# A fifth early group in a graph kernel's second pass, and row slots released by the product

### What is the reference?

```python
# layer 0: a gated message per edge, summed by target node
edge_input = concat([x[src], edge_attr], -1)              # 96 + 32
messages = gelu(edge_input @ mW1 + mb1) @ mW2 + mb2
gates = sigmoid(gelu(edge_input @ gW1 + gb1) @ gW2 + gb2)
aggregated = segment_sum(messages * gates, dst, 6250)
update = gelu(concat([x, aggregated], -1) @ uW1 + ub1) @ uW2 + ub2
x = layernorm(x + layernorm(x + update) * ln_g + ln_b)
# layer 1: a graph convolution
deg = segment_sum(edge_weight, dst, 6250) + 1
msg = (x @ W)[src] * dinv[src] * edge_weight * dinv[dst]  # dinv = 1 / sqrt(deg)
out = segment_sum(msg, dst, 6250) + self_loops + b
x = layernorm(x + out)
```

### What was edited?

Group 12 becomes a fifth early group, with its early part in turn 5. It was dense; group 27, which was gathered, becomes dense, so 48 dense groups stay. Of the 50 gathered groups (early ones among them) five are now fetched ahead of the full node table and 45 after it; they were four and 46. A row slot of pass 2 is released when TensorE's product has read it, no longer when VectorE has added the sums. The early columns no longer lie at equal steps, so VectorE's setup handles each early group by an instruction of its own. The buffer of early rows holds two groups, used in turn. Small tiles move into scratch regions.

```diff
@@ -28,11 +28,11 @@
 HH = -(-NB // 2)
 HW = HH * WD
 TW = TG * WD
-EARLY = (3, 5, 7, 9)
-RUNS = ((0, 1), (10, 1), (12, 7), (20, 3), (24, 1), (26, 1), (28, 1), (30, 1), (32, 1), (34, 1), (36, 1),
-        (39, 2), (42, 1), (44, 1), (46, 1), (48, 1), (50, 1), (52, 1), (54, 1), (57, 1), (59, 2), (62, 1),
-        (64, 1), (66, 1), (68, 1), (70, 1), (72, 1), (74, 1), (76, 1), (78, 1), (80, 1), (82, 1), (86, 1),
-        (88, 1), (90, 3), (94, 1))
+EARLY = (3, 5, 7, 9, 12)
+RUNS = ((0, 1), (10, 1), (13, 6), (20, 3), (24, 1), (26, 3), (30, 1), (32, 1), (34, 1), (36, 1), (39, 2),
+        (42, 1), (44, 1), (46, 1), (48, 1), (50, 1), (52, 1), (54, 1), (57, 1), (59, 2), (62, 1), (64, 1),
+        (66, 1), (68, 1), (70, 1), (72, 1), (74, 1), (76, 1), (78, 1), (80, 1), (82, 1), (86, 1), (88, 1),
+        (90, 3), (94, 1))
 DENSE = [g for first, n in RUNS for g in range(first, first + n)]
 PAIRS = (1, 1) + 22 * (2,) + (1, 1)
 NTURN = len(PAIRS)
@@ -51,7 +51,7 @@
 READY = 2
 SPILLS = [len(range(r, TWOS, READY)) for r in range(READY)]
 CELLS = 2 * HW
-EARLY_IN = {1: (0, 1), 3: (2, 3)}
+EARLY_IN = {1: (0, 1), 3: (2, 3), 5: (4,)}
 EARLY_TURN = list(EARLY_IN)
 TAKES = (0, 1, 4) + 21 * (2,) + (1, 2)
 HOTS = 6
@@ -91,7 +91,6 @@
 
 TURNS2, PLACE, PARTS = second_pass()
 assert len(DENSE) * TG == 2 * TWOS and sum(PAIRS) == len(DENSE) and not set(EARLY) & set(DENSE)
-assert all(b - a == 2 for a, b in zip(EARLY, EARLY[1:]))
 assert all(a + b <= HOTS for a, b in zip(TAKES, TAKES[1:]))
 assert max(len(turn) + len(EARLY_IN.get(q, ())) for q, turn in enumerate(TURNS2)) <= MAX_TURN
 assert ND + ED == P and NB == TURNS and SLOTS % 2 == 0 and LEFT == 2
...
@@ -220,7 +217,7 @@
         spare_g, spare_2, spare_c = [a[0:TW, :, :].rearrange("p m c -> p (m c)") for a in (h_g, h2, h2_c)]
         sum_rows = spare_g[:, 0:2 * ND]
         hot_node = spare_g[:, 2 * ND:2 * (ND + W)].rearrange("p (m w) -> p m w", m=2)
-        early_rows = spare_2[:, 0:NE * ND].rearrange("p (e c) -> p e c", e=NE)
+        early_rows = spare_2[:, 0:2 * ND].rearrange("p (e c) -> p e c", e=2)
         early_node = spare_c[:, 0:NE * W].rearrange("p (e w) -> p e w", e=NE)
         xs = sb("xs", [P, ND])
         stats = sb("stats", [P, LAST + 2, 6])
@@ -574,7 +571,7 @@
                 pool.wait_ge(s_xsw, 16 * NB)
                 for i, g in enumerate(GATHERED):
                     if i >= SLOTS:
-                        pool.wait_ge(s_acc2, PLACE[GATHERED[i - SLOTS]] + 1)
+                        pool.wait_ge(s_win3, PLACE[GATHERED[i - SLOTS]] + 1)
                     if i == len(GATHERED) - 1:
                         last_gathers(g, slot_of(i))
                     elif i >= NE:
@@ -848,7 +845,7 @@
                 pe.wait_ge(s_early_node, 1)
                 for m, e in enumerate(es):
                     col = len(TURNS2[q]) + m
-                    nc.tensor.matmul(ps_win[0:ND, W * col:W * (col + 1)], early_rows[:, e, :], early_node[:, e, :],
+                    nc.tensor.matmul(ps_win[0:ND, W * col:W * (col + 1)], early_rows[:, e % 2, :], early_node[:, e, :],
                                      start=True, stop=True)
 
             def early_part(q, es):
@@ -1018,8 +1015,8 @@
                         done = nc.scalar.activation(made, half, ACT.Copy)
                     done.then_inc(s_early_out, 1)
                 act.wait_ge(s_early_sums, es[-1] + 1)
-                nc.scalar.activation(early_rows[:, es[0]:es[-1] + 1, :],
-                                     ps_hid[0][0:TW, 0:2 * ND].rearrange("p (e c) -> p e c", c=ND),
+                nc.scalar.activation(early_rows[:, 0:len(es), :],
+                                     ps_hid[0][0:TW, 0:len(es) * ND].rearrange("p (e c) -> p e c", c=ND),
                                      ACT.Copy).then_inc(s_early_rows, 1)
 
             def usual2():
@@ -1126,7 +1123,6 @@
             dve.wait_ge(s_idx[0], 16)
             dve.wait_ge(s_idx[1], 16)
             dve.wait_ge(s_bcast8, 1)
-            of_early = lambda a: a[:, TG * EARLY[0]:TG * (EARLY[0] + 2 * NE)].rearrange("p (e s) -> p e s", s=2 * TG)[:, :, 0:TG]
             rel8, high8, low8 = [spare[:, NT * i:NT * (i + 1)] for i in range(3)]
             high8, low8 = high8.bitcast(i32), low8.bitcast(i32)
             nc.vector.tensor_copy(node_of[:, :], node_ps)
@@ -1135,15 +1131,19 @@
                 nc.vector.tensor_tensor(rel8[:, mine], dst_i[:, mine], low_nodes, ALU.subtract)
             nc.vector.tensor_scalar(high8, idx[:, :], 7, None, ALU.logical_shift_right)
             nc.vector.tensor_scalar(low8, idx[:, :], P - 1, None, ALU.bitwise_and)
-            nc.vector.tensor_scalar(idx_early[:, :].rearrange("p (e k) -> p e k", k=TG), of_early(idx), DONE_B * P, None, ALU.min)
+            for e, g in enumerate(EARLY):
+                nc.vector.tensor_scalar(idx_early[:, TG * e:TG * (e + 1)], idx[:, TG * g:TG * (g + 1)], DONE_B * P, None, ALU.min)
             nc.vector.drain()
             nc.vector.tensor_copy(src_low, low8)
-            nc.vector.tensor_copy(src_early[:, :].rearrange("p (e k) -> p e k", k=TG), of_early(low8))
+            for e, g in enumerate(EARLY):
+                nc.vector.tensor_copy(src_early[:, TG * e:TG * (e + 1)], low8[:, TG * g:TG * (g + 1)])
             nc.vector.scalar_tensor_tensor(cell[:, :, 0:1], column(high8), float(WD), column(rel8), ALU.mult, ALU.add)
             nc.vector.drain()
             nc.vector.tensor_scalar(cell[:, :, 1:2], cell[:, :, 0:1], float(-HW), None, ALU.add)
-            nc.vector.tensor_scalar(cell_early[:, :].rearrange("p (e k) -> p e k", k=TG),
-                                    of_early(cell[:, :, 0:1].rearrange("p t o -> p (t o)")), float(-DONE_B * WD), None, ALU.add).then_inc(s_bcast8, 1)
+            for e, g in enumerate(EARLY):
+                last = nc.vector.tensor_scalar(column(cell_early[:, TG * e:TG * (e + 1)]), cell[:, TG * g:TG * (g + 1), 0:1],
+                                               float(-DONE_B * WD), None, ALU.add)
+            last.then_inc(s_bcast8, 1)
 
             def over_window(ap):
                 return ap.rearrange("p (k o) -> p k o", o=1).to_broadcast([P, TG, W])
```

More of the change, by code:

```diff
@@ L131, in gnn_kernel @@
         win_off = sb("win_off", [P, NW])
-        due_i = sb("due_i", [P, 1], i32)
-        due = sb("due", [P, 1])
         mats = sb("mats", [P, HC + 5 * ND + 1])
@@ L149, in gnn_kernel @@
         lo = sb("lo", [NG, 1])
-        hi = sb("hi", [NG, 1])
-        reach = sb("reach", [NG, 1])
+        hi, reach, extra = [shared[0:NG, 4514 + i:4515 + i] for i in range(3)]
         crossed = shared[0:NG, 4400:4400 + NW]
-        extra = sb("extra", [NG, 1])
         spread = shared[0:NG, 2860:2860 + 3 * NG + 1]
@@ L170, in gnn_kernel @@
         win_i = spare[:, 5 * NT + 2 * NG + HC:5 * NT + 2 * NG + HC + NW].bitcast(i32)
+        due_i = spare[:, 5 * NT + 2 * NG + HC + NW:5 * NT + 2 * NG + HC + NW + 1].bitcast(i32)
+        due = spare[:, 5 * NT + 2 * NG + HC + NW + 1:5 * NT + 2 * NG + HC + NW + 2]
         before, lo_all = [spare[:, 5 * NT + NG * i:5 * NT + NG * (i + 1)] for i in range(2)]
```

### Where does the old version spend its time?

How to read it: one execution, slowest core, us unless ns; L and a number is a source line. 1 busy time by engine, 2 the same in 40 slices (tenths; PEclk the granted TensorE clock), 3 DMA queues, 4 the chain that set the end, 5 groups by cost and what they waited for, 6 DMA issues and landing times.

```text
span 1504.9 us, 27016 instructions
## 1 busy us (share of the span) xinstructions
PE 1399.4 (93%) x9260; PEld 1158.5 (77%) x9261; DVE 1087.2 (72%) x2883; ACT 537.1 (36%) x835; POOL 1119.5 (74%) x1192
## 2 busy tenths in 40 slices
PE   3899999999999999999999999987999999999897
PEld 2677777777777777767776777767999999999897
DVE  7688899989998888888989888867434343333244
ACT  1355555555555555555555555540000000000000
POOL 7777777777777777777777777775777777777774
PEclk9899999999999999999999999988999999999998
DMA  3454655555555556555655565557567877777772
GB/s 101 134 152 150 178 168 165 155 175 167 168 168 175 157 161 186 158 152 166 187 168 155 154 183 163 155 180 265 204 208 278 288 270 274 262 266 263 263 239 64
DMA packets 137992, 283.06 MB, mean 188 GB/s; under 512 B 53235, under 2 KB 102387, under 8 KB 137852
## 3 DMA queue, kind: packets, MB, share of 16 engines
q1 hardware_dynamic: 88860, 208.35, 38.1%
q0 software_dynamic: 37760, 58.07, 17.6%
q10 hardware_dynamic: 11232, 14.85, 3.4%
HBM read 176.08 MB, written 105.09 MB: 187 GB/s over the span
## 4 chain that ended last, share of the span: by engine, by line
PE 72%; POOL 7%; DVE 4%; issue 4%; DMA 4%; ACT 3%; DVEq 2%; SPq 0%; ACTq 0%
PE ps_hid L662 15%; PE ps_hid L685 11%; PE ps_xt L741 11%; PE ps_xt L685 10%; PE ps_win L605 8%; POOL rows L534 7%; PE ps_xt L632 5%; PE ps_hid L659 4%; DMA large<-b_table 4%; PE ps_win L823 3%; ACT large L913 3%; PE ps_bt L702 1%; DVE shared L1250 1%; PE ps_bn L716 1%; PE ps_bn L795 1%
## 5 line engine op out<-in xcount | busy, mean ns | idle before, releaser
L534 POOL DMA_INDIRECT rows<-in_x_nat,idx x782 | 742.0, 949 | 238.3 <-issue 238.0
L534 POOL DMA_INDIRECT rows<-x1s_table,idx x360 | 339.9, 944 | 118.5 <-issue 108.5
L741 PE MATMUL ps_xt<-large,x_nat 128*96 128x160 f32 (+1 forms) x2548 | 352.2, 294 | 13.8 <-DMA large<-b_table 12.8
L741 PEld LDWEIGHTS ps_xt<-large,x_nat 128*96 128x96 f32 x2548 | 334.6, 164 | 17.2 <-issue 9.3
L662 PE MATMUL ps_hid<-mats,large 128*128 128x192 f32 x1568 | 321.3, 328 | 0.0
L662 PEld LDWEIGHTS ps_hid<-mats,large 128*128 128x128 f32 x1568 | 268.3, 191 | 44.2 <-issue 31.5
L913 ACT ACTIVATE large<-ps_hid 128x768 f32<-128x768 f32 x196 | 159.1, 812 | 165.1 <-PE ps_hid L662 165.1
L1250 DVE TENSOR_TENSOR shared<-cell,ps_fix 128x2000 f32<-128x2000 f32 x96 | 213.8, 2227 | 0.0
L685 PE MATMUL ps_hid<-shared 128*128 128x500 f32 x384 | 184.0, 601 | 22.5 <-ACT large L913 22.5
L685 PE MATMUL ps_xt<-shared 128*128 128x500 f32 x384 | 179.8, 591 | 5.9 <-DVE shared L1250 5.9
L953 ACT ACTIVATE shared<-ps_hid 128x1000 f32<-128x1000 f32 x96 | 96.5, 1005 | 199.4 <-PE ps_hid L685 199.4
(11 more groups left out here) (177 smaller groups left out, 1473.1 us busy)
## 6 DMA issues: line engine op xcount, KB each, us to landing
b_table<-shared SPq DMA_DIRECT2D x192, 500.0 KB
large<-b_table SPq DMA_DIRECT2D x96, 1000.0 KB, 5.2
rows<-in_x_nat,idx POOLq DMA_INDIRECT x782, 2.7
large<-in_edge_t ACTq DMA_DIRECT2D x96, 128.0 KB
rows<-x1s_table,idx POOLq DMA_INDIRECT x366, 2.8
large<-in_x_t SPq DMA_DIRECT2D x7, 336.0 KB
x_nat<-in_x_nat SPq DMA_DIRECT2D x7, 336.0 KB
out_nodes<-shared SPq DMA_DIRECT2D x46, 48.0 KB
```

What stands on the lines that cost most here:

```text
L534: nc.gpsimd.indirect_dma_start(out=rows[slot][:, k, :], out_offset=None, in_=table, in_offset=bass.IndirectOffsetOnAxis(ap=idx[:, TG * g + ...
L741: mm = nc.tensor.matmul(raw_sums(q), x_nat[:, c, :], stored_cells(q, c), start=(c == 0), stop=(c == NB - 1))
```

### How fast was the old version?

| | |
|---|---|
| median of 3 runs | 1506.62 us (1505.29 to 1507.15) |
| profiled execution | 1506.69 us, span 1504.9 us |
| TensorE matmul busy | 1399.4 us, 93% |
| VectorE busy | 1087.2 us, 72% |
| GpSimd busy | 1119.5 us, 74% |
| ScalarE busy | 537.1 us, 36% |
| chain that ended last | PE 72%, GpSimd 7%, DVE 4%, issue 4%, DMA 4% |

### What did the forecast say?

GpSimd's gathers were taken to set the last third of pass 2, with TensorE next. Late turns -9.6, early part +5 and +0.5 gave about -4 us: 1502.3 us, range 1497 to 1507.5.

### What happened to the run time?

New time over old: 1.0021, so close to no change.

The changed kernel takes 1510.3 us (median of 42 runs, 1506.72 to 1514.93) beside 1507.18 us for the kernel before (42 runs on the same chips). The ratio is 1.0021, 95% interval 1.0014 to 1.0027: slower by 3.1 us, where 4 us less was forecast.

A forecast was written before the change was run, and what follows sets the result against it.

The forecast's parts named there:

- the number of dense groups, of gathered products and the bytes loaded stay: Whole kernel: the counts of dense groups and gathered products and the bytes loaded do not change; no time was entered for them.
- The gain in the late turns: Pass 2, turns 15 to 23: eight turns can fall from 19.2 to 18.0 us each, 9.6 us in all.
- TensorE's best: Pass 2, turns 4 to 15 of the kernel before: TensorE's gathered products stand 18.0 us apart per turn.
- The early part: Pass 2, turn 5: a fifth early part on TensorE costs about 5 us with its waits for copies.
- The way named to the other side: Pass 2: the single early part costs 8 to 9 us, only 4.5 us returns, about 1511 us; slower was given 0.12.
- The slot release: Pass 2, row slots: release by the product moves almost nothing, since GpSimd's waits for slots cost 0.9 us.
- The setup's up to 1 us: Start of the kernel: a dozen small VectorE instructions cost up to 1 us.

### Why was the prediction wrong?

The forecast was 1502.3 us, a gain of 4 us, and the kernel took 1510.3 us, 3.1 us more than before.

- **The main cause of the outcome: two output parts (three finished node blocks each) fell into one turn.** The fifth early group moves the list of gathered groups by one, so group 8 is summed in turn 5 and no longer in turn 4. Blocks 2 to 4 need it, and so become ready together with blocks 5 to 7. VectorE has one buffer for finished blocks; it waited 6.8 us for the first part's store, which was issued behind 2 MB of table loads, added the sums of turn 6 late, and TensorE stood and then ran below full clock (0.83 granted over 10 us). The step from the gathered products of turn 6 to those of turn 7 took 26.3 us in place of 18.5. With the changed kernel's output parts spread again to one a turn, and nothing else altered, it took 1504.4 us, 0.9981 (0.9970 to 0.9991) of the kernel before. So the bunching cost about 6 us, give or take 1.9. With a second output buffer alone the changed kernel took 1506.8 us, by the ratios 3.3 us less, give or take 2.2: that much was the wait for the store and what hung on it. In that step the second buffer took away 4.7 of the 7.8 us; what stayed is 1.8 us of the second part's own work on TensorE and 1.2 us more of waiting for the table.

- **The step that failed: "the number of dense groups, of gathered products and the bytes loaded stay".** The sum went by amounts, and the amounts did stay. What moved was when an output part is ready; its term, about +6 us, is missing. It could have been had from the code, by listing for each part the turn of its last group before and after.

- **The gain in the late turns, forecast at 9.6 us, was right.** Eight gathers fewer, ten microseconds of GpSimd, moved into its 9.1 us wait ahead of the pass; the 4.5 us of waits for rows vanished, and turns 15 to 23 went from 153.7 to 143.5 us, 10.2 us less. That is 17.9 us a turn, where the forecast took 18.0 as TensorE's best.

- **The early part, the small product for group 12's edges from the last ten blocks, was forecast at 5 us.** It added 4.4 us to its turn, about half of the 9.1 us that two early parts together added to theirs. What it cost in time is less sure. With the output parts spread it was about 3 us, give or take 2.6: 1504.4 us with it and 1501.9 us without it (its edges left out). With the output parts together, leaving it out made no difference that could be seen (1509.7 us beside 1510.3).

- **The way named to the other side, an early part as dear as the pair, 8 to 9 us, was not what happened.** It cost 4.4 us in its turn, and the time went up for a reason that was not on the list.

- **The whole bill of pass 2**, from the first gathered product to the last, in the two profiled executions: 0.8 us less up to the end of turn 5, 4.4 more for the early part, 7.8 more for the two output parts, 1.9 more from turn 7 to 15, and 10.2 less in the late turns, 3.1 us more in all. The 1.9 us have no term in the forecast either, and their cause is open; they are there with the output parts spread too (2.0), and that kernel gained 2.9 us by the ratio, not 4.

- **The slot release moves nothing that can be seen, as forecast.** With slots released by the addition again the kernel took 1510.25 us, though GpSimd then waited 5.1 us for additions, 4.5 of them in turn 3.

- **The setup's up to 1 us is not seen.** Just behind the setup, at 54.3 us, the same activation of ScalarE came within 0.1 us of the kernel before, and in the five other kernels with five early groups between 1.0 us earlier and 0.9 us later.

- **A slack used up made the miss dearer.** The two output parts put together in the kernel before cost 6.7 us in the same turn, but 1.8 us of the time by the ratio, from 0.6 less to 4.2 more (medians 1508.0 beside 1506.8 us): its 4.5 us of waits for GpSimd's rows were gone, and the late turns, which GpSimd had paced, gave 5.9 us back. After the change GpSimd is no longer in the chain that ended last, and the same two parts cost about 6 us.

### What carries over to other kernels?

When work is moved between turns, list for every consumer of the results the turn in which its last input is ready, before and after; two in one turn can cost more than all that was saved, where they share one buffer (here 6 us against the 3 us that the change is worth without it). A buffer whose stores were issued behind 2 MB of loads on the same queue came free only 9.3 us after the first of them: use two such buffers in turn, or spread their users. And taking the pacing engine's work away makes the next engine's delays count for more (here 6 us where the kernel before lost about 2, give or take 2.4), so look for those first.

### What did the runs show that was not expected?

Pass 2 begins at another time in every execution: the first gathered product stood at 1040.28 us before, 1042.08 in the changed kernel, and between 1039.72 and 1043.55 in the six experiments. The difference comes mostly in single steps of about 1 us in the first pass, at other groups in each trace; one is the 0.95 us of "issue" at 967.31 us in the chain of the changed kernel. Runs of one kernel spread accordingly (1503.0 to 1510.96 us for the kernel before), so an effect of 3 us is read from pass 2 alone or from many runs: from the first gathered product to the end of the last, the profiled executions took 454.05 us before and 457.19 after, 3.1 us more, which is the difference of the medians. A single execution's pass 2 is no median either: without the fifth early part it was 0.5 us shorter than before, and the median of its ten runs 0.23% above. All six executions with five early groups began pass 2 later than both with four (1040.60 us or more beside 1040.28 or less); eight executions are too few to say whether that is more than chance.

What the steps are stays open. From turn 7 to 15 the changed kernel and all six experiments were 1 to 3 us slower than the kernel before (145.0 to 147.0 us beside 144.2), the one with four early groups too; why stays open.
